# Gates broadcast by transfers, shorter inverse roots, and four reorderings in a two-part image block

**Profiler page.** How to read it: one execution, slowest core, us unless ns; L and a number is a source line. 1 busy time by engine, 2 the same in 40 slices (tenths; PEclk the granted TensorE clock), 3 DMA queues, 4 the chain that set the end, 5 groups by cost and what they waited for, 6 DMA issues and landing times.

```text
span 144.2 us, 2454 instructions
## 1 busy us (share of the span) xinstructions
PE 136.8 (95%) x757; PEld 110.7 (77%) x757; DVE 116.5 (81%) x316; ACT 82.5 (57%) x148; POOL 55.7 (39%) x58
## 2 busy tenths in 40 slices
PE   6999999999997999999998999999999999999990
PEld 2345555999993949686786799999999999999940
DVE  6798957999874698979954999978997898989613
ACT  2796946222433434955796446776656767567530
POOL 8899598200000000701917553323323252533340
PEclk9999999999999999999999999999999999999999
DMA  4699300000000000000000100010010001000101
GB/s 126 242 220 272 90 0 5 0 2 0 0 5 0 0 2 0 0 5 0 0 0 0 41 0 5 0 41 5 0 41 0 0 0 41 0 0 7 38 0 41
DMA packets 3750, 4.43 MB, mean 31 GB/s; under 512 B 1934, under 2 KB 3290, under 8 KB 3644
## 3 DMA queue, kind: packets, MB, share of 16 engines
q1 hardware_dynamic: 3338, 3.86, 10.4%
q10 hardware_dynamic: 402, 0.44, 0.9%
HBM read 3.42 MB, written 0.88 MB: 30 GB/s over the span
## 4 chain that ended last, share of the span: by engine, by line
PE 81%; ACT 7%; DVE 6%; DMA 2%; issue 2%; ACTq 0%; DVEq 0%
PE psum L955 15%; PE psum L956 15%; PE psum L957 14%; PE psum L980 9%; PE psum L1127 6%; PE psum L990 3%; PE psum L993 3%; PE psum L988 3%; PE psum L1051 3%; PE psum L1100 3%; DMA pars<-par 2%; ACT diag_hi L456 2%; ACT xn_lo L452 1%; PE psum L1054 1%; PE psum L950 1%
## 5 line engine op out<-in xcount | busy, mean ns | idle before, releaser
L440 POOL TENSOR_TENSOR xs<-xs,yg 96x384 f32<-96x384 f32 x23 | 26.5, 1151 | 41.9 <-DVE yg L890 37.3
L661 DVE TENSOR_TENSOR h_lo<-hf,h_hi 128x768 fp32r<-128x768 f32 x27 | 36.9, 1366 | 5.2 <-ACT hf L554 4.7
L955 PE MATMUL psum<-xn_hi,w_hi 97*128 97x384 f32 (+1 forms) x72 | 28.7, 399 | 0.1
L554 ACT ACTIVATE hf<-psum 128x768 f32<-128x768 f32 x27 | 21.8, 809 | 7.6 <-PE psum L957 7.6
L956 PE MATMUL psum<-xn_hi,w_lo 97*128 97x384 f32 (+1 forms) x72 | 24.3, 337 | 0.0
L957 PE MATMUL psum<-xn_lo,w_hi 97*128 97x384 f32 (+1 forms) x72 | 24.2, 337 | 0.0
L433 POOL TENSOR_TENSOR xs<-xs,pr 96x384 f32<-96x384 f32 x6 | 6.4, 1085 | 39.1 <-DVE gs L707 31.4
L955 PE MATMUL psum<-h_hi,w_hi 128*96 128x384 f32 x54 | 18.5, 342 | 0.0
L956 PE MATMUL psum<-h_hi,w_lo 128*96 128x384 f32 x54 | 18.1, 336 | 0.0
L957 PE MATMUL psum<-h_lo,w_hi 128*96 128x384 f32 x54 | 18.1, 336 | 0.0
L955 PEld LDWEIGHTS psum<-xn_hi,w_hi 97*128 97x128 f32 x72 | 13.6, 188 | 3.3 <-issue 2.1
(11 more groups left out here) (170 smaller groups left out, 246.4 us busy)
## 6 DMA issues: line engine op xcount, KB each, us to landing
xs<-x SPq DMA_DIRECT2D x1, 864.0 KB, 9.5
out<-xs SPq DMA_DIRECT2D x6, 144.0 KB, 1.9
w1s<-w SPq DMA_DIRECT2D x1, 576.0 KB
w2s<-w SPq DMA_DIRECT2D x1, 576.0 KB, 6.3
xT<-xt SPq DMA_DIRECT2D x1, 432.0 KB, 4.6
xT<-xt SPq DMA_DIRECT2D x1, 288.0 KB, 3.8
pars<-par ACTq DMA_DIRECT2D x1, 196.5 KB
cst<-consts ACTq DMA_DIRECT2D x1, 170.0 KB, 4.6
```

The lines of the kernel that those rows point to most:

```text
L440: pool.tensor_tensor(cols(xs, c), cols(xs, c), cols(yg, e), ALU.add).then_inc(acc_done, 1)
L554: act.activation(cols(hf, p % 2, 2 * CH).rearrange("p (j n) -> p j n", n=CH), src, ACT.Gelu).then_inc(gelu_done, 1)
L661: dve.tensor_tensor(lo, h, hi.bitcast(F32), ALU.subtract).then_inc(h_split, 1)
L955: pe.matmul(o, w_hi, m_hi, start=start, stop=False)
```

**Timings so far.**

| | us |
|---|---|
| median of 3 runs (146.13 to 146.77) | 146.39 |
| the profiled execution: its own time | 146.13 |
| its span | 144.2 |
| busy in the span: PE / DVE / ACT / POOL | 136.8 / 116.5 / 82.5 / 55.7 |

**Computes.**

```python
x = x + conv_attention(_ln_c(x))   # qkv 1x1, 2x2 max pool, 3x3 depthwise; q, k normalised by their length;
                                   # 8 heads of 12x12 scores over 576 pixels; four top-k softmaxes, summed;
                                   # times v, gelu, repeated 2x2, 1x1 projection
t = tokens(x)                      # 2304 tokens of 96
t = t + ffn(_ln_t(t))              # below
```

```python
scores = einsum('bsd,de->bse', x, gate_w) + gate_b
probs = softmax(scores); masked = probs * top2_mask
masked = masked / (sum(masked) + 1e-09)                    # one gate per token and expert
h = gelu(einsum('bsd,edh->ebsh', x, w1) + b1)              # 4 experts, 384 hidden
y = einsum('ebsh,ehd->ebsd', h, w2) + b2
out = einsum('bse,ebsd->bsd', masked, y)
```

**Change tried.** It has five parts, and what follows from them. (1) The gates are turned by one float32 transpose of the 128 x 72 tile, written to a buffer in HBM by one transfer, and read back for each chunk and expert by a transfer that repeats the row over 96 partitions; `spread`, `gates`, the bf16 parts and their preparation go. (2) `rsqrt` takes nine instructions in seven dependent steps. (3) `turn` goes by halves in the order q0, k0, k1, q1, khat is made by halves, and `prefill` has two groups, five tiles ahead of the scores and thirteen behind; the product with v has three parts, as the gelu has. (4) The first pair's four products with high parts go ahead of the two with the low part, and the second projection goes ahead of the turn of chunk 0. (5) The last expert is multiplied, gated, added and sent by halves. With these, chunk 1 has no whole pairs, and ACT makes h_hi for all pairs from chunk 1 on.

```diff
-WHOLE = {0: (0, 1, 2, 3, 4), 1: (1, 2), NCH - 1: (4, 5)}
+WHOLE = {0: (0, 1, 2, 3, 4), 1: (), NCH - 1: (4, 5)}
-HIGH_BY_SCALAR = (0, 2, 4)
-PREFILL = ((3, 4, 5), (6, 7, 8), (9, 10, 11, 12, 0, 1, 2, 13, 14, 15, 16, 17))
+HIGH_BY_SCALAR = (0, 1, 2, 3, 4, 5)
+TURN_ORDER = ((0, 0), (1, 0), (1, 1), (0, 1))
+PREFILL = ((3, 4, 5, 6, 7), (8, 9, 10, 11, 12, 0, 1, 2, 13, 14, 15, 16, 17))
-    return not (is_chunk(c, 0) or is_chunk(c, 1)) and p in HIGH_BY_SCALAR
+    return not is_chunk(c, 0) and p in HIGH_BY_SCALAR
...
+            sp.wait_ge(gT_copied, 1)
+            sp.dma_start(gates.rearrange("e (t p) -> t e p", p=128), gateT[:, :]).then_inc(gates_out, 16)
+            sp.wait_ge(gates_out, 16)
+            for c in range(NCH + 1):
+                if c < NCH:
+                    for e in range(E):
+                        if c:
+                            sp.wait_ge(y_gated, (c - 1) * E + e + 1)
+                        sp.dma_start(cols(gb, e), gates[e, c * CH:(c + 1) * CH].partition_broadcast(C)).then_inc(gb_in[e], 16)
+                if 0 < c < NCH:
+                    sp.wait_ge(acc_done, c * E)
+                    sp.dma_start(out[:, (c - 1) * CH:c * CH], cols(xs, c - 1)).then_inc(out_done, 16)
+            for b in range(2):
+                sp.wait_ge(last_sum, b + 1)
+                sp.dma_start(out[:, last_half(b)], xs[:, last_half(b)]).then_inc(out_done, 16)
...
-                dve.scalar_tensor_tensor(y, t, 1.5, y, ALU.add, ALU.mult)
-                link(dve.scalar_tensor_tensor(u, t, 1.5, t, ALU.add, ALU.mult), beside, 4)
-                link(dve.scalar_tensor_tensor(t, t, 1.5, u, ALU.add, ALU.mult), beside, 5)
-                link(dve.scalar_tensor_tensor(y, t, 1.5, y, ALU.add, ALU.mult), beside, 6)
-                link(dve.tensor_tensor(t, y, y, ALU.mult), beside, 7)
-                link(dve.tensor_tensor(t, t, nh, ALU.mult), beside, 8)
-                return dve.scalar_tensor_tensor(y, t, 1.5, y, ALU.add, ALU.mult)
+                dve.scalar_tensor_tensor(y, t, R_A, y, ALU.add, ALU.mult)
+                link(dve.scalar_tensor_tensor(u, t, R_A, t, ALU.add, ALU.mult), beside, 4)
+                link(dve.scalar_tensor_tensor(t, t, R_A, u, ALU.add, ALU.mult), beside, 5)
+                link(dve.scalar_tensor_tensor(u, t, R_B, t, ALU.add, ALU.mult), beside, 6)
+                return dve.scalar_tensor_tensor(y, u, R_D, y, ALU.add, ALU.mult)
...
-                for k in range(TPC + 7, NT):
-                    if k == NT - 2:
+                for k in range(TPC + 5, NT):
+                    if k == NT - 4:
                         low_from_bank(0)
...
             def output(c, e):
-                dve.wait_ge(gb_copied, c * E + e + 1)
+                dve.wait_ge(gb_in[e], 16 * c + 16)
...
+            for b in range(2):
+                act.activation(khat[:, b * HP:(b + 1) * HP], qkc[:, PIX + b * HP:PIX + (b + 1) * HP], ACT.Copy,
+                               scale=rnorm[:, 1:2]).then_inc(khat_ready, 1)
...
+            for g, b in TURN_ORDER:
+                pe.wait_ge(khat_ready if g else qconv_done, b + 1)
+                turn(g, b)
             prefill(PREFILL[0])
-            pe.wait_ge(khat_ready, 1)
...
-            for b in range(2):
-                pe.matmul(bank(2 + b, cols=HP), attT[:, :], vc[:, b * HP:(b + 1) * HP],
+            for b, t0, t1 in GO_PARTS:
+                pe.matmul(bank(b, cols=(t1 - t0) * 32), attT[:, :], vc[:, t0 * 32:t1 * 32],
...
             projection(0)
+            projection(1)
             turn_back(1, 0)
-            projection(1)
...
+            def turn_gates():
+
+                pe.wait_ge(gate_done, 1)
+                pe.wait_ge(ln[1]["lo"], 5)
+                pe.transpose(bank(5, NT * E, 128), gate[:, :], ident).then_inc(gT_done, 1)
...
+            def opening_products():
+
+                for high in (True, False):
+                    if not high:
+                        pe.wait_ge(ln[1]["lo"], 1)
+                    for j in range(2):
+                        w = slice(j * 128, (j + 1) * 128)
+                        o = bank(j, 128, CH)
+                        if high:
+                            if j == 1:
+                                pe.wait_ge(proj_ready, 1)
+                            pe.matmul(o, w1_hi[:, w], cols(xn_hi, 0), start=True, stop=False)
+                            pe.matmul(o, w1_lo[:, w], cols(xn_hi, 0), start=False, stop=False)
+                        else:
+                            ins = pe.matmul(o, w1_hi[:, w], cols(xn_lo, 0), start=False, stop=True)
+                ins.then_inc(l1_done, 1)
...
+            for b in range(2):
+                y = cols(yg, E - 1)[:, b * CH // 2:(b + 1) * CH // 2]
+                dve.wait_ge(last_l2, b + 1)
+                dve.scalar_tensor_tensor(y, bank(6 - 2 * b, cols=CH // 2), pars[0:C, P_B2 + E - 1:P_B2 + E],
+                                         cols(gb, E - 1)[:, b * CH // 2:(b + 1) * CH // 2],
+                                         ALU.add, ALU.mult).then_inc(last_gated, 1)
+                if b == 0:
+                    dve.wait_ge(acc_done, NCH * E - 1)
+                dve.wait_ge(last_gated, b + 1)
+                dve.tensor_tensor(xs[:, last_half(b)], xs[:, last_half(b)], y, ALU.add).then_inc(last_sum, 1)
...
+            for b in range(2):
+                last_product(j + 2, b, at)
+                last_product(j + 3, b, at + CH).then_inc(last_l2, 1)
```

More of the change, by code:

```diff
@@ L33 @@
 LAG = 2
-IDLE = {"start": 27, "softmax": 2, "turned": 1}
+R_A, R_B, R_D = 1.19462228, 0.8408186804293909, 0.3181392240115599
+R_UNIT = 8.297690914887248
+R_SQ = 1.0 / R_UNIT ** 2
+IDLE = {"start": 27, "softmax": 2}
 BY_SCALAR = (1, 3, 5)
@@ L136, in hi_count @@
     each = NPAIR - len(HIGH_BY_SCALAR)
-    return (2 * NPAIR - EARLY_WHOLE) + (c - 2) * each + sum(not high_by_scalar(c, q) for q in range(p + 1))
+    return hi_count(1, NPAIR - 1) + (c - 2) * each + sum(not high_by_scalar(c, q) for q in range(p + 1))
 def splits(c, p):
@@ L154, in is_chunk, with build @@
     return isinstance(c, int) and c == n
-def build(nc, x, xt, par, b1, w1, w2, const, sel, gbias, out):
+def build(nc, x, xt, par, b1, w1, w2, const, gbias, gates, out):
     ctx = ExitStack()
@@ L294, in build @@
         hi_copied = sem("hi_copied")
[L295 removed]
+        gates_out, gb_in = sem("gates_out"), [sem(f"gb_in{e}") for e in range(E)]
+        y_gated, acc_done = sem("y_gated"), sem("acc_done")
         y0_done = sem("y0_done")
+        last_l2, last_gated, last_sum = sem("last_l2"), sem("last_gated"), sem("last_sum")
         gcompared = sem("gcompared")
@@ L555, in gelu, with take_gates @@
                                ACT.Gelu).then_inc(gelu_done, 1)
[L557 to L567, removed]
+            def take_gates():
+                act.wait_ge(gT_done, 1)
+                act.activation(gateT[:, :], bank(5, NT * E, 128), ACT.Copy).then_inc(gT_copied, 1)
             def keep_outputs(c, q):
@@ L747, in first_norm @@
                     normalise(k)
-                for k in range(FIRST + 9, NT):
+                for k in range(FIRST + 7, NT):
                     statistics(k)
@@ L1141, in chunk @@
                         pe.wait_ge(proj_ready, 2)
-                    first_product(c, p)
+                    if is_chunk(c, 0) and p == 0:
+                        opening_products()
+                    else:
+                        first_product(c, p)
                     if is_chunk(c, 0):
@@ L1214 @@
         "consts": _constants(),
-        "sel": np.tile(np.repeat(np.eye(E, dtype=np.float32), C, axis=1), (3, 1)),
         "gbias": np.tile(f(L0_ffn_gate_b).reshape(1, E), (128, 1)),
@@ L1221 @@
     args = [nc.dram_tensor(n, a.shape, mb.dt.float32, kind="ExternalInput").ap() for n, a in arrays.items()]
+    gates = nc.dram_tensor("gates", (E, TOK), mb.dt.float32, kind="Internal").ap()
     out = nc.dram_tensor("out", (C, TOK), mb.dt.float32, kind="ExternalOutput").ap()
-    build(nc, *args, out)
+    build(nc, *args, gates, out)
     r = run(nc, [arrays], core_ids=[0])
```

155 lines of the change are left out of this document (45 added, 110 removed).

**Effect.** New time over old: 0.970, so faster.

The changed kernel takes 142.31 us (median of four executions, 141.22 to 144.07) against 146.31 for the kernel before beside it; the ratio is 0.970, 95% interval 0.960 to 0.979. The forecast was 139.8, range 138.0 to 143.0: right in direction and inside the range, 2.5 us too fast. The profiled execution took 141.43, its span is 139.6. Executions of one and the same kernel differ in PE's mean granted clock: of these four the one at 0.997 took 141.22, the one at 0.988 (the profiled one) 141.43, and the two at 0.975 and 0.976 took 143.20 and 144.07, the last of which the ratio, one of means, leaves out.

The account below looks back on a forecast made before the run. PE was taken to bound the experts; 0.2 + 4.2 - 1.35 + 3.0 + 0.35 = 6.4 us off the profiled 146.13 gave 139.7, and 139.8 with half the median's 0.26 excess; range 138.0 to 143.0.

Parts of the forecast that it names:

- The loop and the last chunk: From 84 us to PE's end: eighteen spreads at 0.16 to 0.175 us go from PE, gain 3.0 us.
- The roots: Up to 41 us: two steps less of about 0.2 us each are covered by other work, booked at 0.
- The time of the first gates: Chunk 1: ACT's copy at 69.8 plus 4.2 for two transfers plus 0.2 puts the first gates at 74.2 us.
- (b): Rival for the loop: POOL's additions block the splits fully and DVE becomes the bound; 142.2 us, chance 0.08.
- (a): Rival for chunk 1: each trip takes 3.7 us, so the first gates land 3.2 us later; 143.0 us, chance 0.13.
- the term of the stalls: Chunk 1, pairs 2 to 5: PE waits for DVE's late splits, 0.45 + 0.5 + 0.4 = 1.35 us lost.
- the forecast's own sign of under 1.5: Sign to look for: PE stalled under 1.5 us in all at pairs 2 to 5 of chunk 1.
- The other three are issued right behind: Chunk 1: the other three gate reads are issued right behind the first, whose gates come at 74.2 us.
- Two outputs of 0.5: Chunk 1, DVE's list: two outputs priced at 0.5 us each on the way to pair 2's low part at 77.5.
- The rival that gives the port to a late DVE: Rival for chunk 1: DVE gets the port first, no stalls, and the front keeps its 0.5; 138.1 us, chance 0.10.
- The front's 0.5 at the x2 tiles: Attention, 41 to 56 us: x2 tiles 0.5 us earlier, of which 0.2 is left at the first expert pair.
- the end: After PE's end: halves bring the last sum 0.35 us earlier (0.2 to 0.5); the half-size transfer booked at nothing.

Follow-up runs that it names:

- nine-step version: "Pair 3 whole" with the nine-step roots of the kernel before put back; 139.10 us.
- Pair 3 whole: Changed kernel with three idle matmuls before the opening products, chunk 1's pair 3 unsplit, and DVE's outputs (0,0) to (0,3) and (1,0) behind pair 2's split; 139.01 us.

**Why the forecast was right, and where its size was off.**

**Right.** The mechanism: PE bounds the experts, and what is taken from it there is gained. The loop and the last chunk gave 3.0 us as booked, with turns of 12.58 (12.6) and DVE at 9.97 (10.0). The roots gave 0, and the scaled scores still wait for PE. With no wait for gates the program takes 138.06, where the forecast without its stalls was 139.8 - 1.35 = 138.45.

**Luck.** The time of the first gates, 74.2, came out by the two misses named above. And the measured 142.3 is nearer to rivals (b), 142.2, and (a), 143.0, than to the forecast, but neither happened: PE has no wait in a loop turn, so DVE is not its bound, and the write and the first read took 2.2 and 2.6 us, not 3.7.

**The step that failed is the term of the stalls**: 1.35 booked, 3.1 to 3.2 at full clock, against the forecast's own sign of under 1.5. Three parts of it were mis-sized or missing:
- "The other three are issued right behind" was taken to mean that they land together. The second landed 1.09 later, so DVE waited 1.60 + 0.54 instead of 1.1.
- "Two outputs of 0.5": the second stood beside POOL's addition of the first and took 1.03. The forecast charged POOL's additions to the splits alone. That made the split of pair 2 end 0.9 late (78.4 for 77.5). PE came 0.4 earlier than booked (76.7 for 77.1), as the front had kept more of its gain; together the pause is 1.76 instead of 0.45.
- For pair 3 the forecast looked at its split. Its product also writes the bank that output (1,0) has to empty, and that output stands behind the split in DVE's list: 0.91 in the profile with a full clock there, 1.38 and 1.54 where the pause at pair 2 is removed, 0.72 where the split is taken away.

The rival that gives the port to a late DVE was weighed by the rule that whichever starts first has it (the Trainium skill, SBUF — State Buffer, section Who interferes with whom). The trace agrees with the rule, and shows that the case here was the one the forecast took (1.65): POOL's addition had begun 0.32 ahead of the split, which ended 0.82 behind it and took 1.67. DVE was late, but its own output had just released POOL.

**Missing altogether was the clock.** The forecast took 2.4 GHz throughout, as the earlier trace rows show it. The mean clock was under 0.99 in nine of the ten executions of the change; in the two that were profiled it fell right behind the new pause. A short fall there costs little, since PE would have waited at pair 3 anyway; a long one costs 1.4 to 2.1 us there and 3.2 at the opening, and where it lay in the two slowest executions of the first measurement isn't seen. In the median of four this is 142.31 - 141.22 = 1.1.

**The two small terms were too low.** The front's 0.5 at the x2 tiles was to shrink to 0.2 at the first pair, because ACT's projection copy would hold up the second tile; in the chip's order that tile's products followed the first's at 53.84 without a gap, and the order is worth 0.76 in profiles, 0.90 in medians. Of the end, the smaller transfer was booked at nothing and gives 0.2 to 0.4, about as much as the sums, whose gain (0.27, where 0.35 was booked) POOL's addition hid in the changed kernel.

Together: 139.8 + 1.8 (stalls) + 1.1 (clock) - 0.4 (what the program without waits did better) = 142.3. This closes by construction: each term is a difference of the measured times above.

**What stays open**: why the clock falls in one execution and not in the next with the same pause, and why short or long; and whether the opening's pause is the cause of the falls there. DVE's gating of the last expert started 0.13 us behind its product in the kernel before and in the nine-step version, and about 0.5 behind it with the last expert whole and in "Pair 3 whole"; nothing in the profiles tells what it waited for.

**What to carry to other kernels.**

When a wait is added, follow the waiting engine's list to each buffer and bank that stands behind it: here removing the first stall showed the second at once, of 1.4 to 1.5 us, and the edit that eased both (one pair left whole, its output moved ahead) brought most of the gain. Price every operation that stands beside another engine's, not only the long ones, and don't take transfers issued together as landing together. A pause on a bounding PE may cost its clock on top of its length, differently in each execution, so look at several executions before taking a median for the program's time.

**What the runs showed of the hardware that was not expected.**

- Of four reads issued together, each repeating one row over 96 partitions (144 KB), the first two landed about 1.1 us apart (outputs at 74.19 and 75.28; the others are not seen, since nothing waited for them); the median of all 24 such reads from issue to landing was 2.7 us, against 2.0 for 144 KB going out and 1.6 for 72 KB.
- PE's granted clock fell to 0.50 behind a pause of 1.76 us and, in some executions, behind one of 0.67 us; it stayed there for 3.4 us or for about 7, and other executions of the same kernels, such as one at a mean clock of 0.997, show next to none of it. Behind pauses of 1.38 and 1.54 us (one profile each) it didn't fall.
- With eight idle matmuls in the pause the clock stayed at 1.00 there in the one profiled execution; that they are the reason isn't shown.
